# Loads on GpSimd's queue, stores on SyncE's, one store semaphore for each chunk of a ring

**Profile.** One profiled execution on the slowest core, in us unless ns is written; L12 is line 12 of the kernel. 1 busy time (PEld: TensorE's weight loads), 2 busy tenths in 40 slices (PEclk: granted clock), 3 DMA queues, 4 the chain that ended last, 5 costly groups with the idle time before them and its releaser, 6 DMA issues.

```text
span 1495.9 us, 15685 instructions
## 1 busy us (share of the span) xinstructions
PE 1458.8 (98%) x5996; PEld 421.3 (28%) x5996; DVE 1386.8 (93%) x802; ACT 1317.1 (88%) x1538; POOL 0.2 (0%) x4
## 2 busy tenths in 40 slices
PE   6799999999999999999999999999999999999998
PEld 2223222232222322223222232322223232222322
DVE  2999999999898898998999999999999999999995
ACT  6799999989888888988999989999999999999665
POOL 0000000000000000000000000000000000000000
PEclk9899999999999999999999999999999999999999
DMA  9577776788778777788777777777787777777334
GB/s 399 204 290 301 294 310 267 276 274 273 275 276 279 260 261 278 271 276 305 299 310 270 316 286 303 301 276 308 285 309 294 279 307 288 302 297 279 150 150 171
DMA packets 39386, 417.00 MB, mean 279 GB/s; under 512 B 4368, under 2 KB 4368, under 8 KB 6544
## 3 DMA queue, kind: packets, MB, share of 16 engines
q1 hardware_dynamic: 39312, 416.01, 73.5%
HBM read 211.52 MB, written 204.47 MB: 278 GB/s over the span
## 4 chain that ended last, share of the span: by engine, by line
PE 70%; DMA 23%; DVE 4%; issue 1%; SPq 1%; ACT 1%; DVEq 0%
DMA out_dram<-ring 18%; PE ps L501 14%; PE ps L492 13%; PE ps L495 13%; PE ps L504 13%; PE ps L493 11%; PE xsum L445 3%; DMA edges<-x_dram 2%; DMA ring<-x_dram 2%; DVE z L391 2%; DVE q L381 2%; PE xsum L437 1%; SPq L161 1%; DVE z L398 0%; ACT ring L231 0%
## 5 line engine op out<-in xcount | busy, mean ns | idle before, releaser
L391 DVE TENSOR_TENSOR z<-q 128x3104 f32<-128x3104 f32 x128 | 434.2, 3392 | 30.8 <-PE ps L505 27.3
L398 DVE SCALAR_TENSOR_TENSOR z<-ring,z 128x3104 f32<-128x3104 f32 x128 | 434.1, 3392 | 3.8
L381 DVE TENSOR_TENSOR q<-ring 128x3112 f32<-128x3112 f32 (+1 forms) x128 | 426.1, 3329 | 0.3
L222 ACT COPY ps<-ring 128x1536 f32<-128x1536 f32 x256 | 373.9, 1461 | 22.6 <-ACT ring L234 0.7
L231 ACT ACTIVATE ring<-ps,bias 128x1024 f32<-128x1024 f32 x256 | 284.9, 1113 | 106.3 <-PE ps L502 106.1
L492 PE MATMUL ps<-z,wts 128*128 128x512 f32 x512 | 291.2, 649 | 4.1 <-DVE z L319 3.2
L502 PE MATMUL ps<-z,wts 64*128 64x512 f32 x512 | 290.5, 646 | 0.0
L501 PE MATMUL ps<-z,wts 64*128 64x512 f32 x512 | 290.5, 646 | 0.0
L437 PE MATMUL xsum<-ring,const 64*64 64x512 f32 x1024 | 273.6, 619 | 9.9 <-DMA ring<-x_dram 9.8
L205 ACT ACTIVATE unused<-ring 128x2048 uint8<-128x2048 f32 x128 | 247.0, 1930 | 37.5 <-DMA ring<-x_dram 37.2
L495 PE MATMUL ps<-z,wts 64*64 64x512 f32 x1024 | 277.7, 618 | 0.0
(11 more groups left out here) (64 smaller groups left out, 577.8 us busy)
## 6 DMA issues: line engine op xcount, KB each, us to landing
ring<-x_dram SPq DMA_DIRECT2D x128, 1560.0 KB, 6.7
out_dram<-ring SPq DMA_DIRECT2D x128, 1560.0 KB, 6.2
edges<-x_dram SPq DMA_DIRECT2D x16, 390.0 KB, 7.6
const<-consts_dram SPq DMA_DIRECT2D x1, 641.0 KB, 10.7
```

The lines of the kernel that those rows point to most:

```text
L222: act.copy(ps[:, p % 2, :, :].rearrange("p t (r c) -> p t r c", c=W), rows).then_inc(seeded, 1)
L381: dve.tensor_tensor(q_rows(s, 1, whole)[:, :, 1:ROW], rows_of(img, r, whole)[:, :, 1:ROW], rows_of(img, r + 1, whole)[:, :, 0:ROW - 1], AL ...
L391: dve.tensor_tensor(z[:, g % 2, :, 1:ROW - 1], q_rows(s, 0, SUB)[:, :, 1:ROW - 1], q_rows(s, 1, SUB)[:, :, 2:ROW], ALU.add).then_inc(s_rea ...
L398: dve.scalar_tensor_tensor(out=zs, in0=rows_of(img, SUB * s, SUB)[:, :, 1:ROW - 1], scalar=5.0, in1=zs, op0=ALU.mult, op1=ALU.subtract).th ...
```

**Starting point.**

| | us |
|---|---|
| median of 3 executions | 1540.8 |
| lowest, highest | 1474.91, 1546.09 |
| the profiled execution | 1497.66 |
| its span | 1495.9 |
| TensorE busy | 1458.8 (98%) |
| VectorE busy | 1386.8 (93%) |
| ScalarE busy | 1317.1 (88%) |

**Computes.**

```python
def _L0_conv_ref(x, merge_w, merge_b):
    lap = jnp.array([[0.0, -1.0, 0.0], [-1.0, 4.0, -1.0], [0.0, -1.0, 0.0]], dtype=x.dtype)
    ...
    out = x + edges           # edges: depthwise 3x3 convolution of x with lap
    ...
    y = lax.conv_general_dilated(out, merge_w, window_strides=(1, 1), padding='VALID', ...)  # 1x1
    return y + merge_b[None, :, None, None]
...
x = x + _L0_conv_ref(_gn(x), L0_conv_merge_w, L0_conv_merge_b)   # _gn: 32 groups, per image
```

**Change tried.** Loads, of the edges and constants too, are issued from GpSimd's queue and stores from SyncE's. Each chunk of the ring has a semaphore for its stores; a load waits for that of its own chunk, and a store waits only for its evacuation.

```diff
-        stored = sem("stored")
+        stored = [sem(f"stored{k}") for k in range(AHEAD)]
...
-        @block.sync
-        def _(sp):
+        @block.gpsimd
+        def _(pool):
             def load(g):
                 img, c = divmod(g, SUBS)
-                sp.dma_start(flat(img, SUB * c, SUB),
-                             x[img, c * CHUNK:(c + 1) * CHUNK].rearrange("(p n) -> p n", p=P)
-                             ).then_inc(loaded[g % AHEAD], 16)
+                pool.dma_start(flat(img, SUB * c, SUB),
+                               x[img, c * CHUNK:(c + 1) * CHUNK].rearrange("(p n) -> p n", p=P)
+                               ).then_inc(loaded[g % AHEAD], 16)
...
+            for g in range(AHEAD, NSUB):
+                img, c = divmod(g - AHEAD, SUBS)
+                pool.wait_ge(stored[g % AHEAD], 16 * (g // AHEAD))
+                load(g)
+                if c == 2 and 0 < img < B - 1:
+                    pool.wait_ge(q_ready, SUBS * img)
+                    load_edges(img + 1)
+
+        @block.sync
+        def _(sp):
             for g in range(NSUB):
                 img, s = divmod(g, SUBS)
                 sp.wait_ge(evacuated, 2 * (g + 1))
-                sp.dma_start(out[g], flat(img, SUB * s, SUB)).then_inc(stored, 16)
-                if g + AHEAD < NSUB:
-                    sp.wait_ge(stored, 16 * (g + 1))
-                    load(g + AHEAD)
-                if s == 2 and 0 < img < B - 1:
-                    sp.wait_ge(q_ready, SUBS * img)
-                    load_edges(img + 1)
-            sp.wait_ge(stored, 16 * NSUB)
+                sp.dma_start(out[g], flat(img, SUB * s, SUB)).then_inc(stored[g % AHEAD], 16)
+            for k in range(AHEAD):
+                sp.wait_ge(stored[k], 16 * ((NSUB - k + AHEAD - 1) // AHEAD))
```

More of the change, by code:

```diff
@@ L155, in conv_preact_kernel @@
         block = ctx.enter_context(nc.Block())
-        @block.sync
-        def _(sp):
+        @block.gpsimd
+        def _(pool):
             def load(g):
                 img, c = divmod(g, SUBS)
-                sp.dma_start(flat(img, SUB * c, SUB),
-                             x[img, c * CHUNK:(c + 1) * CHUNK].rearrange("(p n) -> p n", p=P)
-                             ).then_inc(loaded[g % AHEAD], 16)
+                pool.dma_start(flat(img, SUB * c, SUB),
+                               x[img, c * CHUNK:(c + 1) * CHUNK].rearrange("(p n) -> p n", p=P)
+                               ).then_inc(loaded[g % AHEAD], 16)
             def load_edges(img):
-                sp.dma_start(edges[:, img % 2, :],
-                             x[img, SUBS * CHUNK:SUBS * CHUNK + EDGE].rearrange("(p n) -> p n", p=P)
-                             ).then_inc(edges_loaded[img % 2], 16)
+                pool.dma_start(edges[:, img % 2, :],
+                               x[img, SUBS * CHUNK:SUBS * CHUNK + EDGE].rearrange("(p n) -> p n", p=P)
+                               ).then_inc(edges_loaded[img % 2], 16)
             for g in range(2):
                 load(g)
-            sp.dma_start(const[:, :], consts).then_inc(consts_loaded, 16)
+            pool.dma_start(const[:, :], consts).then_inc(consts_loaded, 16)
             for g in range(2, AHEAD):
```

**Predicted.** Bounds in turn: TensorE at 88.1 us an image, and SyncE's store-load loop. From 1497.7 us, 33 us removed gives 1465, plus a few us for GpSimd's loads: 1470 us predicted, range 1455 to 1525 us.

**After the run.** Slower: a run takes 4.8% more time than it did.

The kernel became slower: 1558.07 us (median of 4 executions, 1547.32 to 1559.05) against 1517.12 us before (4 executions, 1474.91 to 1546.09). The ratio is 1.0481, with a 95% interval of 1.0345 to 1.0618. This ratio leaves out those executions of the kernel before that were over 1.5% above its fastest; against the slowest of before, 1546.09 us, the change costs under 1%. What changed most is the spread: the kernel before is often fast, the changed one never.

What follows compares the result with a forecast made beforehand.

Steps and rivals of the forecast that it cites:

- perhaps a microsecond more for each: Added cost at the loads: GpSimd builds their transfers, perhaps a microsecond more for each.
- this is hidden: At the loads: landing 6.7 us after issue against 11 us of TensorE a chunk hides GpSimd's extra, except at the start.
- SyncE's order held the stores back: In SyncE's queue: store, wait for landing, load, only then the next store, although its chunk has been evacuated.
- its removal brings 33 us: Phase from 307 to 680 us, about four images: taking the queue's loop apart saves 4 x 8.4 = 33 us.
- the 837.0 us: Sign of the loop's cost in SyncE's queue: the load's issue waited 837.0 us for stores in 116 cases.
- TensorE sets the floor: Between 1000 and 1380 us TensorE is busy throughout; its 88.1 us an image stay after the change.
- the slow phases: Earlier stretches where transfers make the chain: 96.44 us between evacuations; the median execution would have about nine such images.
- The rival named: GpSimd's loads slow, through VectorE or fighting stores: 100 us or more an image, 1600 us; slower by over 2% 0.09.

**Why the prediction was wrong.**

The prediction was a gain, to 1470 us; the time went up to 1558.07 us. The main cause: a load issued from GpSimd starts about half a microsecond later, 0.26 us later behind the landing of the store that frees its chunk and 0.27 us later from its issue to its first packet, and the round of store and load, from the end of a chunk's evacuation to the landing of the load in its place, has no such room. With no transfer on GpSimd, loads on SyncE's queue and stores on ScalarE's, the kernel took 1466.83 us; with each load then issued 0.33 us later it took 1551.94 us (1527.96 to 1563.91; the two ran on two chips, on which the kernel before had medians of 1486.01 and 1483.28 us).

- **The step that failed: GpSimd adds "perhaps a microsecond more for each", and "this is hidden".** The size was even too high, but it isn't hidden. The prediction compared one load, 6.7 us, with the 11 us that TensorE needs for a chunk. But a load can't start before the store of its chunk has landed, so what recurs in every chunk is store and load together: 5.2 and 6.4 us nearly alone in the kernel before, 11.6 us, where chunks are evacuated 10.4 to 12.2 us apart, 11.0 on the average. They already overlap a little. A later load overlaps more of the next store; both then run longer on the same 16 engines (load 9.3 us, store 10.4 us), the next load is later still, and the round goes from 12 us to 20. The statistics need the load within about 17 to 19 us. So the cost is not 0.53 us a chunk but a tipping over into long rounds: 11 of 15 images took over 90 us in the profiled execution of the changed kernel, 4 of 15 in that of before. It is true that 0.53 us for each of 116 loads makes 61 us, which is also the difference of these two executions. But 14 of the 15 images of the changed kernel took either 89 to 92 or 96 to 99 us, and not 4 us (8 x 0.53) more each; and 0.33 us for each load would make 38 us, where it cost the kernel with two queues 85 us and the one with one queue 110.
- **Also wrong: that SyncE's order held the stores back, and that its removal brings 33 us.** As a sign of that order's cost the prediction gave the 837.0 us in which the load's issue waited for stores. But the load waits for that store in either kernel: 1351.4 us in GpSimd's queue after the change. What the order cost is the wait of a store behind its evacuation, and the trace of before has only 18.9 us of it in 127 stores, 2.5 us at most. After the change 1 store of 127 was issued while an older one was under way, and with the waits of the stores put back the kernel took 1554.74 us, the same. Part of the change was thus without effect. Sharing one queue isn't free once rounds are long, though: with each load issued 0.33 us late, the kernel with loads and stores on SyncE's queue in the old order took 1592.85 us, and the one with stores on ScalarE's queue 1551.94.
- **Right: TensorE sets the floor, and the slow phases are what can be gained.** Images of 89 to 90 us occur in the changed kernel too, and of 88 us with the waits of the stores put back. With both queues run by engines other than GpSimd (SyncE loads, ScalarE stores), the kernel took 1466.83 us, 3 us from the forecast, so the forecast was the time of another change. Whether that beats the kernel before isn't settled: the fastest executions took 1464.76 and 1464.82 us, the slowest 1499.70 and 1536.86, and 1 of 10 was over 1490 us, where the kernel before had 9 of 19.
- **The rival named: right side, and half of its mechanism.** It had VectorE hold GpSimd up, or loads and stores fight, for 100 us or more an image and 1600 us in all, at a chance of 0.09. Loads and stores do lengthen each other in the long rounds, but it is the late load that brings them together, and an image took 99.2 us at most. VectorE did not hold GpSimd up: GpSimd's issue of a load took nearly the same time throughout, though VectorE was busy 89% of the span. The view of that line in the changed kernel (duration ns, minimum, median, maximum):

```profile
L161 POOL DMA_DIRECT2D ring<-x_dram x128: 527/527/664, 1.3 to 1431.0; - x128
```

The Trainium skill, "SBUF — State Buffer", section "SBUF: two separate sides", warns that a GpSimd-issued DMA can starve for descriptors while VectorE runs an operation in a two-port performance mode. At 527 to 664 ns an issue, this trace shows no such stall; whether VectorE ran an operation in that mode it does not say. In 4 of 116 loads the first packet came only 3.7 to 4.9 us after the issue, while the next store, issued within 1 us of the load, moved first. That happened to a load of SyncE's queue too, with the delay put in and no GpSimd (4.6 us).

The Trainium skill, "DMA: Bandwidth & Descriptors", section "Latency and other measured facts", gives the first byte about 0.6 us after issue for SyncE's and ScalarE's path and about 1 us for GpSimd's. The traces agree in the direction, with 0.95 us to the first packet for SyncE and 1.22 us for GpSimd; the measured difference is 0.27 us, and it is this that counts here.

What stays open: which of the two parts of the half microsecond weighs more, as neither was tried alone with GpSimd's loads; whether something else in GpSimd's transfers adds to them; and what tips one image and not the next.

**What to carry to other kernels.**

When a buffer is stored and then loaded again, add up the store, the time from its landing to the load's issue, and the load, and hold the sum against the time per chunk and against the moment at which the data are needed; a load alone against the chunk's time says nothing. Where this sum is about as long as the chunk's time, a few tenths of a microsecond can lengthen it much more than by themselves (here from 12 to 20 us), since a late load slows the next store and is slowed by it. Before freeing a wait, read from the trace how long the thing that is to be freed really waited.

**What the runs showed of the hardware beyond this.**

Given the same late load, two queues stand it better than one. With a delay of 0.35 us from a store's landing to the issue of its load, the kernel with loads on SyncE's queue and stores on ScalarE's took 1551.94 us, and the kernel with both on SyncE's 1592.85. On one queue a store also stands behind the late load, and the stores waited 79.1 us in all for their issue after evacuation, against 3.8 us with two.

TensorE's clock pays a little too. The changed kernel before, in and after a late load, by busy time in stretches (us, then busy us of PE, PEld, DVE, ACT and POOL; granted clock, share of the DMA engines' time, GB/s):

```profile
420.00:436.00 16.00, 13.99 (x57) 4.28 (x55) 13.24 (x13) 11.76 (x13) 0.53 (x1) 1.00 0.71 279
436.00:441.00 5.00, 4.86 (x16) 1.15 (x20) 3.79 (x2) 3.21 (x4) 0.53 (x1) 0.66 0.64 217
441.00:452.00 11.00, 11.00 (x49) 2.86 (x41) 10.17 (x4) 10.20 (x12) 0.53 (x1) 1.00 0.73 281
```

TensorE had idled for 2 of the 16 us, the granted clock of the next 5 us was 0.66 (part at 1.2 GHz, part at 2.4), and then it was whole again. Over the span the mean granted clock went from 0.994 to 0.987, which by an estimate from these figures is at most 1556.6 x 0.013 - 1495.9 x 0.006 = 11 of the 61 us between the two profiled executions.
